# Attention scores over 64-row stacks: two heads one under the other, with twelve to sixteen probability slots, in a post-LN transformer block

### Which function is being tuned?

```python
qkv = (jnp.einsum('bnd,ed->bne', x, qkv_w) + qkv_b).reshape(b, n, H, 3 * HD)     # H = 16, HD = 8
q, k, v = jnp.split(qkv, 3, axis=-1)                                             # then (b, H, n, HD)
attn = softmax(jnp.einsum('bhqd,bhkd->bhqk', q, k) * HD ** -0.5, axis=-1)
out = jnp.einsum('bhqk,bhkd->bhqd', attn, v)                                     # then (b, n, d)
x = layernorm(x + jnp.einsum('bnd,ed->bne', out, fc_w) + fc_b + x)
h = silu(tlin(x, w1)) * tlin(x, w2)                                              # 128 -> 512, rows scaled
h = gelu(tlin(h, h1)); h = gelu(tlin(h, h2))                                     # 512 -> 512, twice
x = layernorm(x + tlin(h, w3))                                                   # 512 -> 128
```

### What does the change do?

A stack now holds two heads: head h lies in rows 0 to 63 where it is even and in rows 64 to 127 where it is odd, so 48 rows of parts and 3 rows of the maximum per half. S contracts over 61 rows of one half, T over 64. The S tiles of two heads alternate in their order, the columns of the maxima are laid out so that each half's rows can be copied by a DMA of its own (two for one before), and clearing the stacks takes half the elements. `prob` has 16 slots for 12. The dummy matmuls behind the first 16 S are gone; a step "K" is defined but stands in no order. All five order strings are new. Cut to its core:

```diff
 PE_ORDER = """
-x:0 wq:1 q:2 q:3 v:4 wt:5 wt:6 wt:0 wt:1 wt:2 wt:3 wf:5 x:6 v:0 S:4 S:5 S:6 S:0 S:1 S:4 S:5 S:2 S:6 S:0 S:3 S:1 S:4 m:5 S:2 S:6 S:0 S:3 S:5 T:1 S:4
-T:2 S:6 T:0 m:3 S:1 T:5 P:7 S:2 S:0 S:4 T:3 T:5 S:6 P S:1 S:2 T:3 S:0 T:5 P S:4 S:6 S:1 T:3 T:2 S:5 P S:0 S:4 T:3 S:6 T:2 P m:1 S:5 S:0 S:3 T:4 T:2
...
+x:0 wq:1 q:2 q:3 v:4 wt:5 wt:6 wt:0 x:1 wt:2 wt:3 wt:5 v:1 wf:6 S:0 S:4 S:1 S:6 S:0 S:2 S:4 S:1 S:3 S:6 S:5 S:0 S:2 m:4 S:1 S:3 S:6 S:5 S:4 S:0 S:2
+T:1 T:3 m:6 S:5 T:4 S:1 T:0 S:6 P:7 S:3 S:2 T:4 T:5 P S:0 S:1 T:6 T:4 S:3 P S:5 S:2 T:0 T:6 S:4 P S:1 S:3 T:0 T:5 P S:6 S:2 T:4 T:0 S:1 P S:5 S:3 T:6
...
-    MROW = P - NPART
+    TR = 64
+    MROW = TR - NPART
+    HB = H // 2
...
-    NP = 12
+    NP = 16
...
-        S_TILES += [(g, s0 + c, t, c * NT + t) for c in range(ns) for t in range(NT)]
+        S_TILES += [(g, s0 + 2 * c + e, t, (e * ns // 2 + c) * NT + t) for c in range(ns // 2) for t in range(NT) for e in range(2)]
...
+    def half_of(s, rows):
+
+        return slice(TR * (s % 2), TR * (s % 2) + rows)
...
-        stack = [sb(f"stack{i}", [P, H, N], BF16) for i in range(2)]
+        stack = [sb(f"stack{i}", [P, HB, N], BF16) for i in range(2)]
...
-                            sp.dma_start(stack[i][0:SR, h, :], parts[i][at:at + HD, :, :]).then_inc(rep[j], 16)
+                            sp.dma_start(stack[i][half_of(h, SR), h // 2, :], parts[i][at:at + HD, :, :]).then_inc(rep[j], 16)
...
-                    sp.dma_start(stack[0][MROW:P, s0:s0 + ns, :], mT[0:m_rows(n), 0:P]).then_inc(mrow[n % NG], 16)
+                    rows = m_rows(n) // 2
+                    for e in range(2):
+                        sp.dma_start(stack[0][TR * e + MROW:TR * e + TR, s0 // 2:(s0 + ns) // 2, :],
+                                     mT[rows * e:rows * (e + 1), 0:P]).then_inc(mrow[n % NG], 16)
...
-                    nc.tensor.matmul(space("S", n)[:, :], stack[0][0:MROW, h, qt * P:(qt + 1) * P],
-                                     stack[1][0:MROW, h, :], start=True, stop=True).then_inc(ps_s, 1)
-                    if n < 16:
+                    nc.tensor.matmul(space("S", n)[:, :], stack[0][half_of(h, MROW), h // 2, qt * P:(qt + 1) * P],
+                                     stack[1][half_of(h, MROW), h // 2, :], start=True, stop=True).then_inc(ps_s, 1)
+                    if n < 0:
                         keep_busy(4)
...
-                    nc.tensor.matmul(space("T", n)[:, :], stack[1][:, h, kt * P:(kt + 1) * P],
-                                     stack[0][:, h, :], start=True, stop=True).then_inc(ps_st, 1)
+                    nc.tensor.matmul(space("T", n)[:, :], stack[1][half_of(h, TR), h // 2, kt * P:(kt + 1) * P],
+                                     stack[0][half_of(h, TR), h // 2, :], start=True, stop=True).then_inc(ps_st, 1)
...
-                nc.vector.memset(stack[1][:, GH * j:GH * (j + 1), :].rearrange("p h n -> p (h n)").bitcast(F32), TWO_ONES).then_inc(ones, 1)
+                nc.vector.memset(stack[1][:, 2 * j:2 * j + 2, :].rearrange("p h n -> p (h n)").bitcast(F32), TWO_ONES).then_inc(ones, 1)
...
-                    hi, mid, lo = (mparts[:, i * w:(i + 1) * w] for i in range(NPART))
+                    nm, left = (a.rearrange("p (e c) -> p e c", e=2) for a in (nm, left))
+                    hi, mid, lo = (mparts[:, 0:NPART * w].rearrange("p (e m c) -> p e m c", e=2, m=NPART)[:, :, i, :] for i in range(NPART))
```

More of the change, by code:

```diff
@@ L8 @@
 SP_ORDER = """
-lw lh xin vb zq*2 zk zq zk zq zk zq zk zq mrow zk zq zk zq lh l3 xin mrow more xres spread mrow spread mrow spread mrow spread mrow xres mrow xin
-spread*2 mrow spread mrow spread mrow xres spread mrow*2 spread*2 mrow spread out mrow xres mrow*2 out*4
+lw lh xin vb xin zq*5 zk zq zk zq*2 zk mrow zk*2 lh zk l3 mrow more xres xin spread mrow spread mrow spread mrow spread mrow xres spread mrow spread
+mrow spread mrow spread mrow*2 spread xres mrow spread*2 out mrow spread mrow xres mrow*2 out*4
@@ L11 @@
 """
 PE_ORDER = """
-x:0 wq:1 q:2 q:3 v:4 wt:5 wt:6 wt:0 wt:1 wt:2 wt:3 wf:5 x:6 v:0 S:4 S:5 S:6 S:0 S:1 S:4 S:5 S:2 S:6 S:0 S:3 S:1 S:4 m:5 S:2 S:6 S:0 S:3 S:5 T:1 S:4
-T:2 S:6 T:0 m:3 S:1 T:5 P:7 S:2 S:0 S:4 T:3 T:5 S:6 P S:1 S:2 T:3 S:0 T:5 P S:4 S:6 S:1 T:3 T:2 S:5 P S:0 S:4 T:3 S:6 T:2 P m:1 S:5 S:0 S:3 T:4 T:2
-S:6 q:1 S:5 T:4 S:0 T:2 q:3 S:6 T:4 S:5 T:2 P S:1 T:0 S:4 T:3 hs:2 P S:6 T:0 T:5 S:3 P T:1 S:2 T:0 S:4 T:5 S:6 P T:3 S:1 m:0 T:2 S:5 T:4 T:6 S:3 T:0 P
-S:1 T:2 S:5 T:4 S:3 S:6 T:0 wt:1 S:2 T:4 S:5 T:0 wt:3 S:1 T:6 S:4 T:2 P S:0 S:3 S:5 T:6 wt:1 S:4 T:2 S:0 T:6 wt:3 S:1 T:5 S:2 P m:4 T:0 T:6 S:1 S:3
@@ L18 @@
[L18 to L33, removed]
@@ L34 @@
-W:2 W*3 Y:6
+x:0 wq:1 q:2 q:3 v:4 wt:5 wt:6 wt:0 x:1 wt:2 wt:3 wt:5 v:1 wf:6 S:0 S:4 S:1 S:6 S:0 S:2 S:4 S:1 S:3 S:6 S:5 S:0 S:2 m:4 S:1 S:3 S:6 S:5 S:4 S:0 S:2
+T:1 T:3 m:6 S:5 T:4 S:1 T:0 S:6 P:7 S:3 S:2 T:4 T:5 P S:0 S:1 T:6 T:4 S:3 P S:5 S:2 T:0 T:6 S:4 P S:1 S:3 T:0 T:5 P S:6 S:2 T:4 T:0 S:1 P S:5 S:3 T:6
+T:4 S:0 m:2 q:1 S:6 S:5 q:2 S:4 S:3 x:0 P S:6 T:1 T:5 S:0 wt:2 T:4 wt:1 S:3 T:5 wt:2 S:4 T:6 S:1 T:0 hs:5 P S:3 S:2 T:6 wt:4 S:5 T:1 S:0 T:6 wt:3 S:4
+T:2 S:1 T:5 m:6 P S:0 S:3 S:2 T:4 T:6 P S:5 S:1 T:0 T:4 P S:3 S:6 T:2 S:5 T:0 S:4 T:1 S:3 T:2 P S:6 S:0 T:5 S:4 T:1 L:2 o:3 m:6 S:5 S:0 T:1 T:2 P:7
@@ new lines @@
+S:6 S:4 T:1 T:3 S:2 T:5 S:0 T:1 P S:6 S:3 T:4 T:5 S:2 S:1 T:0 P S:6 T:4 S:5 T:3 S:0 T:2 S:1 T:4 S:6 T:3 P T:5 S:2 T:0 S:4 T:1 m:3 S:6 T:5 S:2 T:0 P
+S:3 T:4 S:1 T:6 T:5 P S:2 T:0 S:3 T:4 S:6 T:1 S:5 T:0 S:2 T:4 P S:3 S:1 S:6 P S:0 S:5 T:4 T:2 v:3 o:1 S:6 S:4 S:0 m:2 T:5 T:3 S:2 T:6 a:5 S:1 T:3 q:4
+q:6 S:0 S:5 S:3 f:2 T:1 T:4 P:7 S:0 T:2 T:1 P S:4 T:2 T:5 x:1 S:3 T:2 S:5 T:0 P S:1 T:6 T:2 X:4 T:0 S:6 T:2 P S:3 T:0 T:2 A:5 B:4 S:1 S:0 T:6 T:2 P
+S:3 S:1 T:6 m:5 S:4 T:0 T:2 S:6 A:3 B:5 S:0 S:1 T:2 T:4 P S:6 S:5 T:0 T:2 S:3 A:4 B:1 S:0 S:6 T:2 T:5 P S:3 T:1 S:4 T:2 A:0 B:5 S:6 S:1 T:2 T:3 P S:4
@@ new lines @@
+S:5 T:6 T:2 S:0 m:3 H:1 o:4 H S:6 S:3 T:5 T:2 S:0 P:7 T:4 S:5 T:6 S:2 H*2 T:3 S:0 T:4 S:5 T:6 P S:2 T:1 T:0 S:3 T:4 P S:5 T:6 S:2 T:1 S:0 H:3 H T:4
+S:6 T:5 S:1 T:2 P T:0 S:4 T:6 S:5 T:1 m:2 H*2 S:0 T:4 S:6 T:2 S:5 H:1 H*2 T:3 S:0 T:4 T:6 S:2 H H:5 T:3 S:0 T:4 S:2 H*2 T:1 S:6 T:3 S:0 S:4 H S:2 T:1
+T:6 P S:3 S:0 P S:5 S:4 m:2 S:3 P S:0 S:5 P S:4 T:3 S:1 T:2 S:0 q:6 o:5 q:4 T:3 a:2 S:1 T:0 S:5 T:6 S:3 P:7 T:4 S:2 T:1 S:0 T:6 T:5 f:3 H:4 S:2 T:1
+S:0 T:6 S:5 H*3 H:3 H T:1 S:6 T:2 H m:4 H H:0 S:1 T:5 S:2 T:4 T:6 H*3 S:3 T:5 S:1 T:4 S:6 H:2 H*2 T:0 S:3 T:5 S:4 T:1 H X:6 S:3 P S:4 S:2 P S:3 P S:6
@@ new lines @@
+S:4 P T:2 S:3 T:0 S:6 A:5 B:4 T:1 T:3 T:2 S:0 S:6 P W:1 m:0 T:4 T:5 S:3 S:6 T:2 W T:0 S:4 T:3 A:5 B:6 T:2 T:0 S:4 P W T:3 T:5 S:6 S:4 T:2 W A:0 B:3
+A:6 Y:5 B:4 T:1 T:2 T:0 P T:5 S:3 S:6 H:1 H o:4 T:2 T:3 S:0 S:6 T:5 P:7 T:4 T:2 S:0 T:3 S:5 P T:6 S:4 T:0 S:2 T:5 H*2 S:3 T:6 S:4 T:0 T:2 H:5 H m:1 H
+S:3 T:6 S:0 T:2 S:1 H H:4 H T:3 S:6 T:2 S:0 T:5 H*2 H:1 H*3 S:6 S:0 P S:4 P S:1 S:6 v:0 S:4 P S:1 T:6 S:0 T:3 P T:4 T:2 T:1 S:5 S:6 P T:0 T:3 T:4 S:2
+S:5 P T:1 T:6 S:0 T:2 S:3 o:5 T:4 S:1 T:0 S:6 H:3 m:2 H*2 a:1 T:4 T:5 S:0 T:2 S:6 H f:1 H:4 H T:0 S:5 T:6 S:3 T:1 H*2 S:2 T:0 T:5 S:6 T:1 H:3 H*2 S:4
@@ new lines @@
+T:2 S:0 T:5 H X:6 H:4 H*2 m:0 H S:3 S:6 A:0 P:7 S:4 S:3 B:6 P S:4 S:3 P S:4 P T:1 S:3 T:6 S:4 A:2 B:3 T:5 T:1 S:0 P T:4 S:6 S:2 T:3 W:0 W T:5 T:1 S:6
+S:4 T:2 W T:3 S:5 T:6 A:1 B:4 T:2 T:3 A:5 W B:6 m:1 T:4 T:2 P Y:0 T:3 T:6 P T:4 P T:1 T:2 T:0 H:3 H o:5 T:6 T:4 P:7 T:1 T:2 T:0 P T:6 T:4 H*2 H:5 T:1
+T:2 T:0 H*3 H:6 T:4 T:3 T:1 H*3 H:2 T:0 T:5 T:4 H*3 T:3 T:1 T:6 P*4 T:0 T:5 T:4 T:2 P T:3 P o:1 H:6 a:0 a:5 H*2 f:4 H H:2 H*3 H:3 H*2 f:7 H H:1 H*3
+X:0 W:5 W A:4 X:6 B:2 A:7 B:3 A:1 B:0 A:4 B:7 W A:2 B:1 W A:6 B:3 A:4 B:0 A:2 B:7 Y:5 H:1643 H*9 H:2075 H*9 H:1643 H*9 H:2075 H*9 W:1 W*3 W:6 W Y:4
@@ L35 @@
+W*2 Y:3
 """
 ACT_ORDER = """
[L38 to L41, removed]
+x q*2 da wt da x wt*2 zk wm zk wm wt wm wt*2 wm*2 m mrow wm e m e*14 m e q*2 x e*2 wt e wt e wt e wm e*2 wt e*2 wt e m e wm e*2 wm e*2 wm e*2 wm e*2 o
@@ L42 @@
+e*2 m e*16 m e*11 o e*2 m e*3 a e q*2 e*6 x e*8 t e u e*2 m e*2 t u e*4 t u e*4 t u e*2 o e m e*5 h e*13 m e h e*4 h e*5 h g e m e o e*2 q*2 e a e*8 h
+e*2 m h e*3 h e*2 h g e*5 t e u e*2 m e*4 t e u e*4 w3 t e t u e u o e*12 h e*3 m e*2 h*3 g e*11 o e*5 m a e*2 h e*4 h e*2 h m h g e u e t e*2 t e u
+e*8 t e u e w3 e u e m e t e*3 o e*10 h e*3 h e*3 h e*3 h g e*8 wg o a*2 h*4 ws t*5 w3 t*3 wg h*16 w3*2
 """
 DVE_ORDER = """
-wq r mid r db mid lo db lo v wf v s*40 r s r s lo s lo s hs s*31 wx s*2 L s*2 or s om s*15 or s om s*2 l1 s l1 s l1 s l1 s l1 s Xh s Xl s*3 t s*5 t s
@@ L46 @@
[L46 to L49, removed]
+wq r mid r lo db mid lo db v*2 wf s*40 r s r s lo s lo s*4 hs s*16 wx s*3 L or s om s*31 v or s om s*4 r s l1 lo l1 s l1 s l1 s r s l1 lo s Xh s Xl
@@ L50 @@
+s*4 t s*6 t s*4 t s*5 t s*4 or om s*37 or om r*2 s*5 lo l1 lo l1 s l1 s l1 s*2 l1 s*7 Xh s Xl s*8 t s*4 t s*3 t l2 t l2*2 s l2 s or om s*7 l2 s*11 v
```

(34 more changed lines are left out.)

### What does the profiler show before the change?

How to read it: one execution, slowest core, us unless ns; L and a number is a source line. 1 busy time by engine, 2 the same in 40 slices (tenths; PEclk the granted TensorE clock), 3 DMA queues, 4 the chain that set the end, 5 groups by cost and what they waited for, 6 DMA issues and landing times.

```text
span 346.1 us, 5553 instructions
## 1 busy us (share of the span) xinstructions
PE 320.9 (93%) x1804; PEld 160.1 (46%) x1804; DVE 248.3 (72%) x516; ACT 237.5 (69%) x433; POOL 150.2 (43%) x227
## 2 busy tenths in 40 slices
PE   8588999999999999999999999989999995899981
PEld 6452323423425444234543334625635361389970
DVE  6579998868788758779998767666477420079973
ACT  4365477987788684976778789487699868528340
POOL 8582081820017960715556304634484924310011
PEclk9899999999999999999999999999999999589995
DMA  6641623211210114211120123400100010000011
GB/s 137 200 86 21 183 82 50 45 24 29 45 31 2 33 26 68 46 31 20 42 35 1 17 33 47 78 1 3 30 1 2 1 32 0 2 0 2 0 32 35
DMA packets 17779, 13.44 MB, mean 39 GB/s; under 512 B 2500, under 2 KB 16597, under 8 KB 17749
## 3 DMA queue, kind: packets, MB, share of 16 engines
q1 hardware_dynamic: 17498, 12.85, 18.0%
q10 hardware_dynamic: 251, 0.20, 0.2%
HBM read 5.51 MB, written 1.05 MB: 19 GB/s over the span
## 4 chain that ended last, share of the span: by engine, by line
PE 69%; ACT 8%; DVE 7%; POOL 6%; issue 4%; DMA 3%; SPq 1%; POOLq 0%; DVEq 0%; ACTq 0%
PE bank L435 20%; PE bank L470 15%; PE bank L455 14%; PE bank L446 12%; DVE negmax L787 4%; PE bank L411 3%; DMA h_nat<-in_L_ffn_h_w_dram 3%; ACT prob L641 2%; ACT h_nat L713 2%; POOL act L996 1%; ACT L641 1%; POOL work L985 1%; PE bank L521 1%; PE bank L428 1%; ACT L713 1%
## 5 line engine op out<-in xcount | busy, mean ns | idle before, releaser
L787 DVE TENSOR_REDUCE negmax<-bank 128x1 f32<-128x512 f32 x256 | 162.5, 683 | 42.9 <-PE bank L446 41.2
L641 ACT ACTIVATE prob<-bank 128x512 f32<-128x512 f32 x256 | 136.8, 601 | 32.4 <-PE bank L455 27.7
L446 PE MATMUL bank<-stack 125*128 125x512 bf16 x256 | 87.7, 382 | 0.8 <-DVE negmax L787 0.5
L455 PE MATMUL bank<-stack 128*128 128x512 bf16 x256 | 85.9, 383 | 1.3 <-DMA stack<-mT 0.7
L470 PE MATMUL bank<-prob,v_sb 128*32 128x512 f32 x512 | 73.0, 613 | 4.6 <-ACT prob L641 4.5
L435 PE MATMUL bank<-act,hT 128*128 128x512 f32 (+1 forms) x320 | 74.8, 377 | 1.1 <-POOL act L996 0.9
L435 PEld LDWEIGHTS bank<-act,hT 128*128 128x128 f32 x320 | 52.4, 194 | 9.7 <-POOL act L996 1.7
L455 PEld LDWEIGHTS bank<-stack 128*128 128x128 bf16 x256 | 22.4, 98 | 54.4 <-issue 35.7
L706 ACT ACTIVATE h_nat<-bank,hs_all 128x512 f32<-128x512 f32 (+1 forms) x40 | 22.9, 603 | 32.3 <-PE bank L435 32.2
L446 PEld LDWEIGHTS bank<-stack 125*128 125x128 bf16 x256 | 23.1, 97 | 45.4 <-issue 29.7
L938 POOL TENSOR_TENSOR rstd<-rstd,mhalf 128x4 f32<-128x4 f32 (+1 forms) x10 | 9.6, 958 | 51.1 <-DVE rstd L768 50.8
(11 more groups left out here) (120 smaller groups left out, 352.3 us busy)
## 6 DMA issues: line engine op xcount, KB each, us to landing
stack<-parts SPq DMA_DIRECT2D x124, 48.0 KB
x_in<-in_L_attn_x_dram SPq DMA_DIRECT2D x4, 256.0 KB, 4.8
h_nat<-in_L_ffn_h_w_dram SPq DMA_DIRECT2D x1, 1024.0 KB, 8.7
work<-in_L_ffn_h_w_dram SPq DMA_DIRECT2D x1, 1024.0 KB, 5.6
res<-in_L_attn_x_dram SPq DMA_DIRECT2D x4, 256.0 KB, 2.6
out_dram<-y SPq DMA_DIRECT2D x3, 256.0 KB, 2.3
work<-in_L_ffn_w_w_dram SPq DMA_DIRECT2D x2, 256.0 KB, 3.0
y<-in_L_ffn_w_w_dram SPq DMA_DIRECT2D x1, 256.0 KB, 5.8
```

The costliest lines, as they stand in the source:

```text
L446: nc.tensor.matmul(space("S", n)[:, :], stack[0][0:MROW, h, qt * P:(qt + 1) * P], stack[1][0:MROW, h, :], start=True, stop=True).then_inc( ...
L455: nc.tensor.matmul(space("T", n)[:, :], stack[1][:, h, kt * P:(kt + 1) * P], stack[0][:, h, :], start=True, stop=True).then_inc(ps_st, 1)
L641: nc.scalar.activation(prob[:, n % NP, :], space("T", n)[:, :], ACT.Exp, scale=SCALE).then_inc(emptied("T", n), 1)
L787: nc.vector.tensor_reduce(negmax[:, g % 2, col:col + 1], space("S", n)[:, :], AX.X, ALU.max, negate=True).then_inc(emptied("S", n), 1)
```

### How long did it take before?

| | before |
|---|---|
| time, median of 3 runs (lowest to highest) | 347.95 us (344.43 to 348.51) |
| profiled execution: its own time / its span | 347.86 us / 346.1 us |
| TensorE (PE) busy | 320.9 us, 93% of the span |
| VectorE (DVE) busy | 248.3 us, 72% |
| ScalarE (ACT) busy | 237.5 us, 69% |
| GpSimd (POOL) busy | 150.2 us, 43% |
| mean granted TensorE clock, of full speed | 0.97 |
| chain of waits that ended last, by engine | PE 69%, ACT 8%, DVE 7%, POOL 6%, issue 4%, DMA 3% |

### What was expected?

TensorE was taken to bound the attention stage: 47 us of hidden score products less 13 us for shape changes leaves 34, and 8 us is lost to waits, so 348 - 34 + 8 = 322 us, 8 times in 10 between 306 and 339.

### Did it help?

The kernel now needs 5.6% less time.

The kernel after took 327.93 us (median of 4 runs, 325.78 to 328.90) against 347.7 us before: a ratio of 0.944, with a 95% interval of 0.938 to 0.951, or about 20 us less. The execution profiled after took 328.33 us with a span of 326.5 us.

What follows compares the result with a forecast made beforehand.

Steps and rivals of the forecast that it cites:

- TensorE as the bound, and two products at once: Attention stage: TensorE limits it, busy 40 and 39.12 of 40 us; score products in separate array halves run two at once.
- The pairs, less the waits: Score products on TensorE: at most 217 hidden, saving 47 us, less 8 us for pairs split by waits for banks.
- The borders: TensorE between scores and neighbouring work: a change of shape costs about 0.1 us, at some 130 further borders 13 us.
- orders and slots at nothing: Whole kernel: nothing taken for sixteen slots, and no term for the new orders as such.
- where the forecast expected no gain: Tail after about 275 us, where only feed-forward work is left: no gain.
- The way to a slower kernel: Attention stage: waits part pairs, clock falls, shape changes remain; about 361 us, 13 above before; slower by over 2%: 0.06.

### Why the forecast held in total, and which of its terms did not

**The main cause.** The kernel became 20 us faster (347.7 to 327.9) because pairs of score products run at the same time in the two halves of the array, and because the new orders take TensorE less often from score products to full-height work and back (71 times for 95) and leave it less idle, so that this pays. Neither part does it alone: with the new orders and one head over 128 rows the kernel took 341.2 us, and with two heads in a stack and the old orders 348.3. Halves are worth 13.3 us in the new orders and nothing in the old ones. The five order strings were only changed together, so which of them matters most is not shown.

**TensorE as the bound, and two products at once: right.** The forecast held that TensorE's time limits the attention stage and that products in separate halves run at once. With both heads' products read from one half of the array and nothing else changed the kernel took 374.8 us, and at the full clock its products started 0.22 us apart again. In the kernel after, 183 of the 512 score products start within 10 ns of the one ahead of them, typically 4 ns behind it. The Trainium skill, "TensorE: Matmul & The Clock Gate", section "The mechanism" in Part 3, has products in different row groups start about 4 ns apart; by that rule the pairs here run as they should, and the trace agrees.

**The pairs, less the waits: over-sized, 47 - 8 = 39 us forecast, 32.5 measured.** The forecast counted how many products could find a partner in the runs of the order, 217, 47 us, and took off 8 for pairs torn apart by waits for banks. (The order has 80 runs of odd length, not 77, so 216 could; in us that is the same.) In the trace 187 were hidden, at 0.217 us each 40.6 us, and those left over stood further apart: between one score product and the next TensorE spends 47.9 us where the same order over 128 rows spends 83.3, a saving of 35.4. TensorE's idle time rose by 2.9 us, from 10.9 to 13.8, which leaves 32.5. The waits lie only in part where the forecast had them, at the banks that VectorE empties. By the releasers that the profile infers, score products that start late behind another one lose about 3.6 us to VectorE, 1.9 to ScalarE and 3.7 to DMAs into the stack, where the same order over 128 rows loses 1.9, 0.7 and 1.9. VectorE is busy for 38.59 us of the 40 from 80 us, as much as TensorE there.

**The borders: the mechanism right, under-sized, 13 us forecast, 18.4 measured.** A change between the half-height and the full array was put at 0.1 us, from the step between the last score product and the products with the values before the change, and 130 borders. Against the same order over 128 rows, 141 borders cost 18.4 us more, 0.13 each. A visit to the feed-forward work costs the most: a score product and four full-width products took 1.15 us over 128 rows and 1.44 with halves. On the way in, from the score product to the second full-width one, it is 0.46 us and 0.65, 0.19 more; on the way back, from the last one to the next score product, 0.23 and 0.32, 0.09 more. So the 0.1 us fits the way back, but that step was no measure for the way into feed-forward work. The Trainium skill, "TensorEngine Tiling (Array Packing)", section "Tiling Modes", says that changing the tiling mode drains TensorE, while changing the tile does not; the trace agrees, with 0.29 us for a visit and back, and pairs at no such cost.

**The step that failed: orders and slots at nothing.** The whole gain, 26 us, was put down to the halves, nothing was taken for the slots, and the orders as such stood in no term. The halves gave 13.3, half of that; the new orders with sixteen slots and without the dummy products gave 6.9 by themselves (348.1 to 341.2). A part of that lies where the forecast expected no gain, in the feed-forward work behind the last exp: it takes 48.0 us in the kernel after, for 50.5 before, and 45.4 in the trace with the new orders over 128 rows, in which the clock did not fall to half there. Slots without the new orders, with the dummies out too, gave about 1 us (348.45 to 347.3, ratio 0.995 with 0.992 to 0.998). The two errors partly cancelled, and so 322 us came near to 327.9. The forecast did count runs, but only in the order after; it did not ask what halves are worth in the order before. Its count of pairs gives 216 there too, but there are 24 more visits to full-width work (95 against 71) and, with halves, an idle time of 22.9 us against 13.8.

**The way to a slower kernel: near, but not taken.** The forecast's strongest rival had waits tear the pairs apart and the clock fall, with the changes of shape left to pay. Something like it is what the old orders make of the halves; there it came out even at 348.3 us, since 171 products still ran together. The clock did not fall in the middle of the kernel after: it is full from 80 to 120 and from 200 to 240 us. It is lower at the start, 0.76 for 0.94 from 12 to 40 us, and the first exp starts at 31.1 us instead of 29.1. The missing dummy products do not explain that by themselves: the kernel before without them and with sixteen slots has its first exp at 27.8 us at a clock of 0.88, and putting them back into the kernel after did not mend it (330.3 us, first exp at 32.7). Around the last exp the clock stands at half for 10.2 us in both kernels.

**What stays open.** The new orders form scores further ahead of the products with the values than fewer than sixteen slots allow, and the halved stacks free the room for these slots, so orders and slots were only parted one way: slots without orders. What the start loses to the clock was not priced. What shortens the work behind the last exp by 2.5 us was not looked for, nor why the clock stayed full there in one trace.

### What carries over to other kernels?

Half-height products pay by the pair and cost by the border. Before the rows are halved, count in the order how often TensorE goes from them to full-height work and back: here a visit to feed-forward work cost 0.29 us, more than the 0.22 of one hidden product. By these two numbers a run of two or three beside such work gains nothing, while a run of four or five hides two products and keeps a gain. A count of possible pairs does not tell it: both orders had room for 216. Change the order together with the shape, and test the shape in both orders before judging it.

### What did the hardware show that was not expected?

- Full-width f32 products start 0.02 us after a bf16 product over 128 rows (117.30 and 117.32 us), but 0.31 us after one over 61 rows (111.69 and 112.00). That difference is not the price: over 128 rows the next full-width product then comes 0.43 us later, for 0.34. Up to that second product the change of shape costs 0.19 us, and 0.09 on the way back. Between neighbouring starts alone a border is misread.
- A busy TensorE is not always granted the full clock: with both heads in one half, the clock was 0.51 of full speed, close to the lower of its two levels, 1.2 GHz, from 30 to 160 us with TensorE busy for 129.34 of the 130 us. In the same execution it was 1.00 from 160 to 326 us with TensorE busy for 165.94 of the 166. What raised it was not tested.
